# Four fused layers on one core: rows kept in SBUF, projection ahead of the state-space stage, and per-batch preparation inside the retention loop

## The edit

The rows stay in one SBUF tile from the start through retention, projection and the state-space stage. The projection comes directly after retention and reads its rows from SBUF; on ScalarE, behind each tile's projection, the row is turned in place into the normalised input `u` of the state-space stage. x1 is still stored, for the finish stage. In retention, the statistics and the gating matrix are made for batch 0 ahead of the loop, and for each later batch inside the chunks of the batch before. Splitting the projection's weights, and the parameters and exponents of the decay tables, are also put into the retention loop; their exponentials go to ScalarE in the first two groups of the projection, and the 64 small products of the kernel by lag to TensorE in its last groups. The first attention unit is loaded during the state-space stage. The barrier with a clearing of semaphores that stood between projection and attention, and the one ahead of the finish stage, are replaced by one behind attention.

```diff
+def kept_to_attention(nc, ctx):
+    def sb(name, shape, dt=F32):
+        return ctx.enter_context(nc.sbuf_tensor("l_" + name, shape, dt))
+    return {"rows": sb("rows", [P, TILES, D]), "ident": sb("ident", [P, P]),
+            "q0": sb("q0", [P, 2, L], F22), "k0": sb("k0", [P, 2, L], F22), "v_in0": sb("v_in0", [P, CH, 4 * HD])}
+def kept_to_ssm(nc, mid):
+    def sb(name, shape, dt=F32):
+        return mid.enter_context(nc.sbuf_tensor("l_" + name, shape, dt))
+    return {"powers": sb("powers", [P, G, P + 1]), "back": sb("back", [P, D * NST + NST]),
+            "z_t": sb("z_t", [P, G]), "c_t": sb("c_t", [P, G]), "quad_c": sb("quad_c", [P, G, 4]), "w128": sb("w128", [P, G]),
+            "mom": sb("mom", [P, TILES, 2]), "terms": sb("terms", [P, 3, TILES]), "factors": sb("factors", [P, 3, TILES]),
+            "shift": sb("shift", [P, TILES]), "undo": sb("undo", [P, TILES]), "minus_half": sb("minus_half", [P, TILES]),
+            "neg_left": sb("neg_left", [P, 1]), "quad_ones": sb("quad_ones", [P, 4]),
+            "d_row": sb("d_row", [1, G, 4]), "last_row": sb("last_row", [1, P])}
+def slot(t):
+    return t % CH * B + t // CH
+def row_of(rows, b, c):
+    return rows[:, c * B + b, :]
...
+        ident, x_all = kept["ident"], kept["rows"]
+        powers, back = kept["powers"], kept["back"]
+        mom, terms, factors, minus_half = kept["mom"], kept["terms"], kept["factors"], kept["minus_half"]
+        w_h, w_l = (kept[x][:, :, 0:3 * D] for x in ("q0", "k0"))
...
+            def x_rstd(b):
+                own = bass.ds(CH * b, CH)
+                pool.wait_ge(s_var, 2 * b + 2)
+                nc.gpsimd.tensor_tensor(rstd[:, own], var_eps[:, own], minus_half[:, 0:CH], ALU.pow).then_inc(s_rstd, 1)
+            x_rstd(0)
             pool.wait_ge(s_const, 80)
...
+                row = row_of(x_all, b, c)
+                nc.gpsimd.tensor_tensor(row, row, sg[:, c % 2], ALU.add).then_inc(c_x1, 1)
+                if c == 3 and not (isinstance(b, int) and b == B - 1):
+                    x_rstd(b + 1)
+                if c == 7 and not (isinstance(b, int) and b == 0):
+                    pool.wait_ge(s_sum, 2 * b)
+                    own = bass.ds(CH * b - CH, CH)
+                    nc.gpsimd.tensor_tensor(factors[:, :, own], terms[:, :, own], minus_half[:, 0:3 * CH].rearrange("p (a b) -> p a b", a=3), ALU.pow).then_inc(s_fac, 1)
...
+            def scale_mix(b):
+                need(dve, s_mixp, b)
                 for c in range(4):
-                    ins = nc.vector.tensor_scalar(bw_g[:, b % 2, c, :], bw_t[:, c, :], gate_col[:, c, b:b + 1], None, ALU.mult)
...
+            def x_statistics(b, c):
+                need(dve, s_xm, b * CH)
+                nc.vector.bn_stats(x_stats[:, c, :], row_of(x_all, b, c)).then_inc(s_xs, 1)
+            def x_moments(b):
+                wait_apart(dve, s_xs, b * CH + CH, s_passed)
+                if not (isinstance(b, int) and b == 0):
+                    wait_apart(dve, s_var, 2 * b, s_passed)
+                for c in range(CH):
+                    nc.vector.bn_aggr(x_mv[:, c, :], x_stats[:, c, :]).then_inc(s_xm, 1)
+            def x_variance(b):
+                own = bass.ds(CH * b, CH)
+                dve.wait_ge(s_xm, b * CH + CH)
+                nc.vector.tensor_copy(moments[:, own, :], x_mv[:, :, :]).then_inc(s_var, 1)
+                nc.vector.tensor_scalar(var_eps[:, own], x_mv[:, :, 1], LN_EPS, None, ALU.add).then_inc(s_var, 1)
+            def keep_mix(b):
+                dve.wait_ge(s_mixp, b + 1)
+                for k in range(2):
+                    diag = mix_w[:, bass.ds(b, 1), k, k * P:(k + 1) * P].rearrange("p o n -> p (o n)")
+                    rest = mix_w[:, bass.ds(b, 1), k, (1 - k) * P:(2 - k) * P].rearrange("p o n -> p (o n)")
+                    nc.vector.tensor_copy(rest, bank[7][:, k * D + (1 - k) * P:k * D + (2 - k) * P]).then_inc(s_mixw, 1)
+                    nc.vector.tensor_tensor(diag, bank[7][:, k * D + k * P:k * D + (k + 1) * P], ident[:, :], ALU.add).then_inc(s_mixw, 1)
+            def next_batch(b, c):
+                if c == 0:
+                    scale_mix(b)
+                if c in (0, 1):
+                    for i in range(4 * c, 4 * c + 4):
+                        x_statistics(b, i)
+                elif c == 2:
+                    x_moments(b)
+                elif c == 3:
+                    x_variance(b)
+                elif c == 4:
+                    keep_mix(b)
+            dve.wait_ge(s_x[0], 16)
+            for i in range(CH):
+                x_statistics(0, i)
...
+            def taps_first(c):
+                if c == 0:
+                    dve.wait_ge(s_wraw, 16)
+                    dve.wait_ge(s_pool, 5)
+                    high_part(nc, w_h, w_raw).then_inc(s_wsplit, 1)
+                elif c == 1:
+                    dve.wait_ge(s_wsplit, 1)
+                    low_part(nc, w_l, w_raw, w_h).then_inc(s_wsplit, 1)
+                    dve.wait_ge(s_ta, 1)
...
+                if 2 <= c <= 5:
+                    gs = slice((c - 2) * 16, (c - 1) * 16)
+                    nc.vector.tensor_tensor(powers[:, gs, :], z_t[:, gs].unsqueeze(2).to_broadcast([P, 16, P + 1]),
+                                            lags[:, :].unsqueeze(1).to_broadcast([P, 16, P + 1]), ALU.mult).then_inc(s_td, 1)
...
+                if isinstance(b, int) and b == 0 and c == 0:
+                    for later in range(1, B):
+                        dve.wait_ge(s_x[later], 16)
+                if not (isinstance(b, int) and b == B - 1):
+                    next_batch(b + 1, c)
+                if c == 5 and not (isinstance(b, int) and b == 0):
+                    factor_terms(b)
+                if c == 6 and not (isinstance(b, int) and b == 0):
+                    factor_sums(b)
+                if isinstance(b, int) and b == 0:
+                    taps_first(c)
+                if isinstance(b, int) and b == B - 1:
+                    taps_last(c)
...
+            def mix(b):
+                pe.wait_ge(s_mixs, 4 * b + 4)
+                need(pe, s_mixw, 4 * b)
                 for i in range(2):
...
+                if c == 2 and not (isinstance(b, int) and b == B - 1):
+                    mix(b + 1)
...
+def phase_qkv(nc, ctx, d, kept):
...
+            def make_u(k, n, t):
+                act.wait_ge(s_hn, k + 1)
+                if is_group(k, 0) and t == 0:
+                    act.wait_ge(s_shift, 1)
+                    act.wait_ge(kept["x1_stored"], 16 * B)
+                own = flat[:, bass.ds(((4 * n + t) * B + batch_of(k, n)) * D, D)]
+                nc.scalar.activation(own, own, ACT.Identity, bias=shift[:, bass.ds(4 * k + t, 1)], scale=factors[:, 2, bass.ds(4 * k + t, 1)]).then_inc(s_u, 1)
...
+                    if not first:
+                        e = 4 * (k - 1) + t
+                        act.wait_ge(s_t, e + 1)
+                        need(act, s_po[t], 32 * (k - 1))
+                        nc.scalar.activation(part[t][0][:, :, :], t_bank[t % 2][:, :].rearrange("p (k n) -> p k n", k=2), ACT.Identity).then_inc(s_p0, 1)
+                    if not last:
+                        act.wait_ge(s_v, 4 * k + t + 1)
+                        need(act, s_vo[t], 16 * k)
...
+            def taps(i):
+                out = ht_bank[0][:, 0:D]
+                if i == 0:
+                    pe.wait_ge(s_exp, 4)
+                    pe.wait_ge(s_ht, Q)
+                    nc.tensor.matmul(out, kept["last_row"][:, :], kept["d_row"][:, :, :].rearrange("p g i -> p (g i)"), start=True, stop=False)
+                for g in range(G * i // 7, G * (i + 1) // 7):
+                    ins = nc.tensor.matmul(ht_bank[0][:, 4 * g:4 * g + 4], powers[:, g, 1:P + 1], kept["quad_c"][:, g, :], start=False, stop=(g == G - 1))
+                if i == 6:
+                    ins.then_inc(s_kp, 1)
...
+def load_first_unit(sp, d, kept):
+    parts_h = d["parts"].rearrange("j (g a e c) n -> j g e c a n", a=2, e=2, c=HD)
+    v_rows = d["v"].rearrange("(b t p) (g c) -> b g p t c", p=P, t=CH, c=4 * HD)
+    for i, (jq, jk) in enumerate(((0, 2), (0, 3), (1, 2))):
+        for e in range(2):
+            rows = slice(64 * e + 16 * i, 64 * e + 16 * i + 16)
+            sp.dma_start(kept["q0"][rows, :, :].bitcast(F32), parts_h[jq, 0, e, :, :, 0:L]).then_inc(kept["qk0_loaded"], 16)
+            sp.dma_start(kept["k0"][rows, :, :].bitcast(F32), parts_h[jk, 0, e, :, :, 0:L]).then_inc(kept["qk0_loaded"], 16)
+    sp.dma_start(kept["v_in0"][:, :, :], v_rows[0, 0]).then_inc(kept["v0_loaded"], 16)
...
+            sp.wait_ge(kept["kpad_zeroed"], 16)
+            sp.wait_ge(kept["kpad_stored"], 16)
...
+            for t in range(4):
+                sp.wait_ge(kept["v_stored"][t], 16 * Q)
+                sp.wait_ge(kept["parts_stored"][t], 32 * Q)
+            load_first_unit(sp, d, kept)
...
-            for t in range(TILES):
-                if t % CH == 0:
-                    dve.wait_ge(s_x[t // CH], 16)
```

(148 more changed lines are left out.)

731 lines of the change are left out of this document (293 added, 438 removed).

## What the kernel has to compute

```python
# layer 0: LN -> retention, times silu of a gated low-rank mix, added to x
q, k, v = x @ weight_q * thetas, x @ weight_k * thetas, x @ weight_v
scores = einsum('bid,bjd->bij', q, k) * where(i >= j, GAMMA ** (i - j), 0)
retained = einsum('bij,bjd->bid', scores, v)
gates = softmax(top2(x[:, 0, :] @ Wr.T))
mixed = x + einsum('be,belh->blh', gates, (x @ A.T) @ Bw.T)
# layer 1 a: x + scan, then a feed-forward
dA = exp(-exp(A_ssm) * dt);  dB = B_ssm * (1 - dA) / exp(A_ssm)
s = s * dA + u_t[..., None] * dB;  y = sum_n s * C_ssm;  u = rmsnorm(x, scale1)
# layer 1 b: causal attention, then 8 experts
h = layernorm(x, ln1_g, ln1_b);  q, k, v = rope(h @ Wqkv)
attn = softmax(mask(q k^T / 4)) v
```

## Where the time went without the edit

| what | value |
|---|---|
| time before, median of 3 | 3365.53 us (3363.06 to 3365.61) |
| the profiled execution's own time | 3364.65 us |
| span of the profiled execution | 3362.9 us |
| TensorE busy (PE) | 2946.4 us, 88% |
| VectorE busy (DVE) | 2183.4 us, 65% |
| ScalarE busy (ACT) | 1350.2 us, 40% |
| GpSimd busy (POOL) | 742.3 us, 22% |
| HBM read, written | 205.51 MB, 134.77 MB |

### Its profile

How to read it: one execution, slowest core, us unless ns; L and a number is a source line. 1 busy time by engine, 2 the same in 40 slices (tenths; PEclk the granted TensorE clock), 3 DMA queues, 4 the chain that set the end, 5 groups by cost and what they waited for, 6 DMA issues and landing times. The chain is left out here.

```text
span 3362.9 us, 61306 instructions
## 1 busy us (share of the span) xinstructions
PE 2946.4 (88%) x23697; PEld 2289.1 (68%) x23697; DVE 2183.4 (65%) x4140; ACT 1350.2 (40%) x1952; POOL 742.3 (22%) x673
## 2 busy tenths in 40 slices
PE   5999918929859999999999688599999999699997
PEld 4999907727735555555555377498999999598886
DVE  5444444849958888888888388365565655475554
ACT  0221112123316777777777454122222222164453
POOL 1222243523410000000000167200000000256565
PEclk8999957969969999999999878699999999899998
DMA  4000052446776666666663264312121221234444
GB/s 125 14 25 25 25 168 64 140 140 241 245 161 95 97 97 99 98 99 99 99 98 68 90 200 143 105 63 74 40 76 68 72 76 38 91 103 119 121 125 94
DMA packets 273693, 337.98 MB, mean 101 GB/s; under 512 B 96499, under 2 KB 218137, under 8 KB 273170
## 3 DMA queue, kind: packets, MB, share of 16 engines
q1 hardware_dynamic: 255394, 300.61, 36.1%
q0 software_dynamic: 12288, 26.51, 3.0%
q10 hardware_dynamic: 5760, 7.36, 0.7%
HBM read 205.51 MB, written 134.77 MB: 101 GB/s over the span
## 5 line engine op out<-in xcount | busy, mean ns | idle before, releaser
L1661 ACT ACTIVATE at_prob<-at_ring 128x1024 f32<-128x1024 f32 x576 | 574.1, 1024 | 255.8 <-PE at_ring L1805 208.2
L1710 DVE TENSOR_REDUCE at_top_a<-at_ring 128x2 f32<-128x1024 f32 (+1 forms) x448 | 468.2, 1070 | 129.3 <-PE at_ring L1779 75.1
L1031 ACT ACTIVATE moe_act_raw<-moe_h_bank,moe_b 128x512 f32<-128x512 f32 x256 | 175.9, 689 | 525.2 <-PE moe_h_bank L1156 524.1
L1779 PE MATMUL at_ring<-at_k,at_q 48*128 48x512 f32 (+3 forms) x1536 | 316.9, 424 | 29.7 <-DMA at_k<-scratch_parts 24.5
L1825 PE MATMUL at_pv<-at_prob,at_v_a 128*32 128x512 f32 (+3 forms) x3072 | 308.5, 496 | 1.7 <-ACT at_pv_sb L1668 0.9
L1800 PE MATMUL at_ring<-at_q,at_k 50*128 50x512 f32 (+3 forms) x1536 | 299.6, 410 | 9.6 <-DMA at_q<-at_top_row 9.6
L1173 PE MATMUL moe_o_bank<-moe_w_h,moe_act_h 128*128 128x256 f32 x1024 | 292.4, 286 | 0.0
L1174 PE MATMUL moe_o_bank<-moe_w_l,moe_act_h 128*128 128x256 f32 x1024 | 289.7, 283 | 0.0
L1175 PE MATMUL moe_o_bank<-moe_w_h,moe_act_l 128*128 128x256 f32 x1024 | 289.7, 283 | 0.0
L1800 PEld LDWEIGHTS at_ring<-at_q,at_k 50*128 50x128 f32 x1536 | 146.4, 187 | 141.7 <-ACT at_prob L1661 56.6
L1779 PEld LDWEIGHTS at_ring<-at_k,at_q 48*128 48x128 f32 x1536 | 149.5, 191 | 135.2 <-issue 51.4
(11 more groups left out here) (322 smaller groups left out, 6920.2 us busy)
## 6 DMA issues: line engine op xcount, KB each, us to landing
scratch_parts<-qkv_part SPq DMA_DIRECT2D x128, 256.0 KB, 2.2
at_q<-scratch_parts SPq DMA_DIRECT2D x192, 128.0 KB, 6.6
at_k<-scratch_parts SPq DMA_DIRECT2D x192, 128.0 KB, 7.1
ssm_hankel<-scratch_kpad SPq DMA_DIRECT2D x32, 512.0 KB, 3.4
scratch_expert_in<-at_zeros SPq DMA_DIRECT2D x32, 512.0 KB, 11.4
moe_xin<-scratch_expert_in SPq DMA_DIRECT2D x32, 512.0 KB, 4.0
scratch_expert_out<-moe_res SPq DMA_DIRECT2D x32, 512.0 KB, 2.9
fin_x<-scratch_x SPq DMA_DIRECT2D x32, 512.0 KB, 5.9
```

What stands on the lines that cost most here:

```text
L1031: nc.scalar.activation(act_raw[f % 4][:, :], h_bank[f % 4][:, :], ACT.Gelu, bias=b1[:, bass.ds(c, 1)]).then_inc(s_a, 1)
L1661: nc.scalar.activation(prob[(NG * k + g) % 3][n][:, :, :], scores, ACT.Exp).then_inc(s_exp, 1)
L1710: ins = nc.vector.tensor_reduce(to[:, qt % 4, :, a], rows[:, :, c:c + width], AX_X, ALU.max, negate=True)
L1779: ins = nc.tensor.matmul(tile[:, 512 * e + c:512 * e + c + width], q_s[v][r, a, qt * P:qt * P + P], k_s[v][r, a, lo:lo + width], start=Tru ...
```

## On the chip

Faster: a run takes 4.1% less time than it did.

| what | before | after |
|---|---|---|
| time, median | 3364.3 us (3361.53 to 3365.61, 4 runs) | 3227.15 us (3224.59 to 3229.98, 4 runs) |
| ratio | | 0.9594 (95% interval 0.9577 to 0.961) |
| span of the profiled execution | 3362.9 us | 3224.7 us |
| HBM read, written | 205.51, 134.77 MB | 186.31, 134.76 MB |
| mean granted clock of TensorE | 0.926 | 0.943 |

The kernel got 137 us faster; 118 us were forecast, and 3227.15 us lies in the range. A seam is here the stretch from the end of one stage's main work to TensorE's first product of the next. The timeline after, with the instructions that begin or end a stretch; it answers to the earlier trace rows.

A forecast was written before the change was run, and what follows sets the result against it. TensorE sets the pace in the loops and waits between them; the change removes those waits. 131 + 28 + 8 - 24 - 15 - 10 = 118 us less gives 3247 us, range 3222 to 3273.

The forecast's parts named there:

- the loop's stretch: Retention loop: lengthened by 24 us of returning mixes on TensorE and 15 us of chunks delayed by VectorE's in-order work.
- the higher clock's 8 us: Local states: following a busy TensorE they run at a higher clock, 8 us gained.
- Seams: Between the loops: TensorE's waits for loads, tables and normalisation fall from 177 us to 46 us, so 131 us go.
- The two new short seams: Retention to first projection product 14 us; into the local states, which find u and tables ready, 5 us.
- Start: Retention's start: loses mixes of seven batches, about 27 us of 30.8 us, and statistics beside them; called 28 us.
- The gating matrices' products (mixes) in the full retention loop: Retention loop, full on TensorE: 112 products of 256 columns, estimated 0.215 us each, add 24 us.
- VectorE's inserted work: Retention loop: VectorE has half its time free but works in order, so some chunks are delayed, 15 us more.
- Projection, forecast 10 us for ScalarE's new work: Projection: ScalarE, busy 19 of 50 us before, gets new work costing 10 us, mostly in the first groups.

## Looking back

### Why the forecast was right in direction, and short by 19 us

The forecast was 118 us, the kernel got 137 us faster. The main cause: TensorE stood idle between the stages (in the seams, the stretches from the end of one stage's main work to TensorE's first product of the next) while VectorE, ScalarE and GpSimd made factors, tables and normalised rows, and this preparation now runs beside stages that TensorE fills. The three seams shrank from 183.4 to 41.8 us, and the start from 81.6 to 39.1 us. Putting single pieces back into the changed kernel raised its 3227.15 us by 24.9 us (the normalised rows u made by VectorE at the seam), 24.3 us (the factors raised to -1/2 by GpSimd in one operation at the seam), 29.2 us (the decay tables made at the seam, in their new form) and 28.3 us (the statistics ahead of the retention loop). The first three act in the seams and come to 78.4 us of the 141.6; such pieces need not add up, since before the change they ran partly side by side.

The rest of the seams was not put back, and is read from the traces alone. The tables also got shorter. Before, ScalarE took exponentials of 8192 columns in 7.12 us and VectorE multiplied all powers by c in 10.65 us; from the first of these exponentials to the first small product of the kernel by lag (the table of the scan's response, made of 64 products of 4 columns) 22.1 us passed. With the tables put back in their new form it was 5.6 us, so about 16 us of the first seam were work that is gone, not work that is hidden. Before, two stages waited 8.7 and 9.8 us at their start for parameters to land. And the stores of the state-space stage's rows with the change of blocks, 26.8 us between that stage and the projection, now fall into the seam ahead of attention, which grew by only 5.3 us. These two come to an estimate of 40 us (8.7 + 9.8 + 26.8 - 5.3). Loading the first attention unit early and the other barriers were not tried apart either.

The single terms missed by more than the total shows (by the spans, 138 us against 118): seams and start gave 25.1 us more than forecast and the loop's stretch was 11.4 us smaller, while the projection stretched 5.1 us more, the higher clock's 8 us did not come, and 3.3 us were lost in the rest. That the total lies in the range is in part luck.

- **Seams, forecast 131 us, measured 141.6.** Right in kind. The sum ended the first seam with the last normalised row (u) at 517.9 us, but the local states, the first products of the state-space stage's main work, began only at 525.6: the 64 small products for the kernel by lag, 27.5 us at a granted clock of 0.50, ended last there. That is 7.7 of the missing 10.6 us. The two new short seams took 11.2 and 2.2 us for the 14 and 5 forecast, the one ahead of attention 28.4 for 27.
- **Start, forecast 28 us, measured 42.5.** The sum priced the products of the gating matrices that left it, 27 us, and only 1 us for all the rest. Behind them TensorE had waited 18.8 us more, among others for aggregations (4.3 us), the addition of the identity (2.4 us) and GpSimd's power over 64 columns (10.6 us); with 8 columns the power takes 1.65 us.
- **The gating matrices' products (mixes) in the full retention loop, forecast 24 us, measured 27.6 for the whole loop.** Right in kind: the work of TensorE is paid for wherever it stands. With the mixes back ahead of the loop it took 340.3 us, 28.5 less (26.8 less than the 367.1 us that the same loop took in two other runs), and the first rows came 24.6 us later.
- **VectorE's inserted work (statistics, scaling, exponents) delays chunks of the retention loop, forecast 15 us: wrong.** It cost nothing measurable. With the mixes moved out, the loop with all the other work in it was as long as before the change (340.3 and 341.2 us), and with the statistics moved out it was 1.8 to 3.5 us shorter. The step that failed was to take in-order issue for a cost though TensorE had a queue of ready work: after the change it waited 0.9 us in all between 90 and 400 us.
- **Projection, forecast 10 us for ScalarE's new work: the cause was wrong.** The projection took 15.1 us more, but with the 64 operations of ScalarE taken out it kept its length (222.7 for 223.2 us), and with the tables taken out it fell by 14.7 us. The price is that of TensorE's 64 small products, 14.8 us in seven pieces, for which the forecast had no term; that 10 and 15.1 lie near each other is luck.
- **Local states at a higher clock, forecast 8 us: wrong.** They took 28.6 us after and 27.8 before, at a mean granted clock of 0.94 both times: before the change too they ran at the upper level for most of their time, so there was nothing to gain.
- **Rows kept in SBUF.** The forecast gave this no term of its own, and rightly: with all rows of the projection loaded from DRAM again the kernel took 3227.51 us. By the code it makes room for the rest: u can be made in place while the projection runs. That the state-space stage finds its rows in SBUF was not tried apart from that.

### What to carry to other kernels

Between two stages that fill one engine, list what that engine waits for, and move it beside an earlier stage if it runs on engines that have time there; here the seams shrank by 142 us, of which, as an estimate from the traces, 16 were work saved and 40 loads and stores that TensorE no longer waits for by themselves. Reading the same rows again from DRAM beside a full engine cost nothing. Work of the full engine itself is no gain merely by moving: the mixes cost 28.5 us in the loop and 24.6 us ahead of it. It does gain where it leaves a place in which the clock was low: the small products took 27.5 us by themselves, at a granted clock of 0.50, and 14.8 us between others, in a stretch at 0.94.

### What the runs showed of the hardware

GpSimd's power costs by the column: 1.65 us for 8, 4.17 us for 24, 10.58 us for 64 and 31.02 us for 192, some 0.16 us each, on 128 partitions. The addition of two tiles of 512 columns by the same engine took 1.27 us, 2.5 ns a column. For such an addition the Trainium skill ("GPSIMD Engine Reference", 3.1 Elementwise) states about 2.6 cycles an element, which at the 1.2 GHz of its Specifications is an estimate of 2.2 ns; the trace's 2.5 ns is near it, and the power is 65 times as dear. Cut into pieces of one batch and put into the retention loop, it cost no measurable time in the loop; the last of the loop's pieces, 4.17 us, stands in the seam behind it.

A record of a busy TensorE does not mean a high clock: in 27 us with 100% busy time, made of products of 4 columns and their weight loads after an idle seam, the granted clock was 0.50 throughout, and a weight load took 333 ns, against 192 between the projection's wide products.
